# One QKV value chunk of 512 columns, a longer warm-up, wider statistics products, and a value load moved behind the shift row's

## The diff under test

The value chunks at places 2 and 3 become one pass: their items share a start, each item multiplies 128 positions with 512 columns of weights, and its result is written and stored as 8 heads instead of 4. The third value chunk stays at 256 columns. So there are 40 items instead of 48. A third place for split weights (in the buffer of the attention's low parts) takes the place of the second in rotation, and both chunks of the pair are split during the three first items of the chunk ahead. The first warm-up has 16 products instead of 10. The statistics products have 128 columns (the two of before, repeated 64 times) instead of 2, in all three uses of the helper. Head 1's loads of q and k stand in the third value chunk. In attention the load of the values three heads ahead stands behind the denominators' store and load and the shift row's load, and no longer ahead of them.

```diff
@@ -103,7 +103,8 @@
         for b in range(QT):
             ins = [i for i, p in enumerate(SAME_PAIRS) if p[1] == b]
             for n, i in enumerate(ins):
-                mm = pe.matmul(self.sums(at)[:, b, :], self.same[:, i, :], self.parts[:, SAME_PAIRS[i][0], :],
+                parts = self.parts[:, SAME_PAIRS[i][0]:SAME_PAIRS[i][0] + 1, :]
+                mm = pe.matmul(self.ps[:, at + 2 * b:at + 2 * b + P], self.same[:, i, :], parts.broadcast_to([P, D, 2]),
                                start=(n == 0), stop=(n == len(ins) - 1))
...
-ITEMS_STORED = 2 * 2 * CT + 3 * NT
+ITEMS_STORED = 2 * 2 * CT + 2 * NT
...
     FIRST = MT
+    PAIR = (2, 3)
+    SLOT = (1, 2, 0, 1, 2, 0, 1, 0, 1)
     items, starts = [], []
     for ci, (kind, part) in enumerate(CHUNKS):
+        if ci == PAIR[1]:
+            starts.append(starts[PAIR[0]])
+            continue
         starts.append(len(items))
         items += [(ci, h, m) for h in range(2) for m in range(MT)] if kind != "v" else [(ci, c, None) for c in range(NT)]
+
+    def next_splits(ci, n):
+        if ci == 1:
+            return (((2, range(0, 4)),), ((2, range(4, 6)), (3, range(0, 2))), ((3, range(2, 6)),))[n] if n < QT else ()
+        after_ci = PAIR[1] + 1 if ci == PAIR[0] else ci + 1
+        return ((after_ci, range(2 * n, 2 * n + 2)),) if ci > 0 and n < QT and after_ci < len(CHUNKS) else ()
+
+    bank = lambda s: s if s < 2 * FIRST else (s - len(items)) % 6
+    def freed(ci):
+        before = [c for c in range(ci) if SLOT[c] == SLOT[ci]][-1:]
+        return [c for c in range(len(CHUNKS)) if c > before[0] and starts[c] > starts[before[0]]][0] if before else None
     ITEMS = att.QKV_ITEMS = len(items)
...
-    WARM = (10, 4, 6)
+    WARM = (16, 4, 6)
-    HEAD_LOADS_AT = [*range(starts[2] + 2, starts[2] + 8), *range(starts[3] + 4, starts[5], 2), *range(starts[5], starts[5] + 6)]
+    HEAD_LOADS_AT = [*range(starts[2] + 2, starts[2] + 8), *range(starts[4], starts[4] + 6), *range(starts[5], starts[5] + 6)]
...
-        wh, wl = split[:, 0, :, :, :], split[:, 1, :, :, :]
+        third = att.pl[:, :, :].rearrange("p r n -> p (r n)")[:, 0:2 * CT * CW].rearrange("p (a t n) -> p a t n", a=2, t=CT)
+        wh, wl = ([split[:, a, 0, :, :], split[:, a, 1, :, :], third[:, a, :, :]] for a in range(2))
...
-                if s == starts[ci] and ci + 2 < len(CHUNKS):
-                    sp.wait_ge(wl_done, CT * (ci + 1))
-                    load_w(sp, ci + 2)
+                for cn in range(2, len(CHUNKS)):
+                    if (s == starts[cn - 2] if cn - 2 != PAIR[1] else s == starts[PAIR[1]]):
+                        sp.wait_ge(wl_done, CT * (cn - 1))
+                        load_w(sp, cn)
...
                 else:
-                    sp.dma_start(v_scr[part * VH:(part + 1) * VH, :, a, :].rearrange("g p e -> p g e"),
-                                 f(ob[:, r, 0:2 * CW]).rearrange("p (g e) -> p g e", g=VH)).then_inc(stored[r], 16)
+                    heads = VH * (2 if ci in PAIR else 1)
+                    sp.dma_start(v_scr[part * VH:part * VH + heads, :, a, :].rearrange("g p e -> p g e"),
+                                 f(ob[:, r, 0:2 * D * heads]).rearrange("p (g e) -> p g e", g=heads)).then_inc(stored[r], 16)
...
             def split_weights(ci, ts=range(CT)):
                 act.wait_ge(w_loaded[ci % 2], 16 * ((ci + 1) // 2))
-                if ci >= 2:
-                    act.wait_ge(mm_done, starts[ci - 1])
+                if freed(ci) is not None:
+                    act.wait_ge(mm_done, starts[freed(ci)])
                 for t in ts:
                     split_weight(ci, t)
...
                     b = (0 if kind == "q" else CT) + part * MT + m
                 else:
-                    dst = ob[:, r, 0:2 * CW].rearrange("p (g k e) -> p g k e", g=VH, k=2)[:, :, 1, :]
-                    act.activation(dst, ps[:, s % BANKS, 0:CW].rearrange("p (g e) -> p g e", g=VH), ACT.Copy).then_inc(hi_done, 1)
-                if s - starts[ci] < QT and 1 <= ci < len(CHUNKS) - 1:
-                    split_weights(ci + 1, range(2 * (s - starts[ci]), 2 * (s - starts[ci]) + 2))
+                    heads = VH * (2 if ci in PAIR else 1)
+                    dst = ob[:, r, 0:2 * D * heads].rearrange("p (g k e) -> p g k e", g=heads, k=2)[:, :, 1, :]
+                    act.activation(dst, ps[:, bank(s), 0:D * heads].rearrange("p (g e) -> p g e", g=heads), ACT.Copy).then_inc(hi_done, 1)
+                for cn, ts in next_splits(ci, s - starts[ci]):
+                    split_weights(cn, ts)
...
-                r, w = s % BANKS, 1 - ci % 2
+                r, w = bank(s), SLOT[ci]
                 for k in terms:
-                    xx, ww = ((xh, wh), (xh, wl), (xl, wh))[k]
+                    xx, of = ((xh, 0), (xh, 1), (xl, 0))[k]
+                    ww = (wh, wl)[of][w]
                     first, last = (t == 0 and k == 0), (t == CT - 1 and k == 2)
                     if m is not None:
-                        mm = pe.matmul(ps[:, r, :], ww[:, w, t, m * P:(m + 1) * P], xx[:, t, a, :], start=first, stop=last)
+                        mm = pe.matmul(ps[:, r, :], ww[:, t, m * P:(m + 1) * P], xx[:, t, a, :], start=first, stop=last)
                     else:
                         h, n = divmod(a * P, HALF)
-                        mm = pe.matmul(ps[:, r, 0:CW], xx[:, t, h, n:n + P], ww[:, w, t, :], start=first, stop=last)
+                        cols, out_of = (split[:, of, :, t, :], ps[:, r, :]) if ci in PAIR else (ww[:, t, :], ps[:, r, 0:CW])
+                        mm = pe.matmul(out_of, xx[:, t, h, n:n + P], cols, start=first, stop=last)
...
             for s in range(2 * FIRST, ITEMS):
                 if s in starts:
-                    pe.wait_ge(wl_done, CT * (items[s][0] + 1))
-                if s >= BANKS:
-                    pe.wait_ge(lo_done, s - BANKS + 1)
+                    pe.wait_ge(wl_done, CT * (items[s][0] + (2 if items[s][0] == PAIR[0] else 1)))
+                before = [p for p in range(s) if bank(p) == bank(s)][-1:]
+                if before:
+                    pe.wait_ge(lo_done, before[0] + 1)
...
@@ -682,8 +707,6 @@
                 if g + HB < HEADS:
                     sp.wait_ge(scores_done, after(i, ST, r * NT + NT - 1))
                     attention_loads(sp, att, qk_scr, g + HB, r)
-                    sp.wait_ge(pv_done, after(i, 2 * ST, 2 * (r * NT + NT) - 1))
-                    v_load(sp, att, v_scr, g + HB, r)
                 if g < HEADS - 1:
                     sp.wait_ge(sums_out, 2 * g + 2 + 2 * HB)
                     sp.dma_start(den_scr[g:g + 1, :], den[g % 2]).then_inc(den_stored[g % 2], 16)
@@ -691,6 +714,9 @@
                     sp.dma_start(den_t[:, g % 2, :], den_scr[g].rearrange("(p c) -> p c", p=P)).then_inc(den_loaded, 16)
                     if g + 2 < HEADS:
                         shift_load(sp, att, g + 2)
+                    if g + HB < HEADS:
+                        sp.wait_ge(pv_done, after(i, 2 * ST, 2 * (r * NT + NT) - 1))
+                        v_load(sp, att, v_scr, g + HB, r)
```

More of the change, by code:

```diff
@@ L342, in qkv_stage @@
             ts = slice(k * QT, (k + 1) * QT)
-            groups.append(GroupStats(mv[:, ts, :], same, mean[:, ts], rstd[:, ts], small[:, k, :, :], parts[:, k, :, :], ps_g[:, k * P:(k + 1) * P],
+            groups.append(GroupStats(mv[:, ts, :], same, mean[:, ts], rstd[:, ts], small[:, k, :, :], parts[:, k, :, :], ps_g[:, k * 2 * P:(k + 1) * 2 * P],
                                      (sem(f"q_dve_ready{k}"), sem(f"q_pe_done{k}"), sem(f"q_act_done{k}"))))
@@ L429, in split_weight @@
             def split_weight(ci, t):
-                act.activation(wh[:, 1 - ci % 2, t, :], wst[:, ci % 2, t, :], ACT.Copy, scale=rstd[:, t:t + 1]).then_inc(wh_done, 1)
+                act.activation(wh[SLOT[ci]][:, t, :], wst[:, ci % 2, t, :], ACT.Copy, scale=rstd[:, t:t + 1]).then_inc(wh_done, 1)
             def split_weights(ci, ts=range(CT)):
                 act.wait_ge(w_loaded[ci % 2], 16 * ((ci + 1) // 2))
-                if ci >= 2:
-                    act.wait_ge(mm_done, starts[ci - 1])
+                if freed(ci) is not None:
+                    act.wait_ge(mm_done, starts[freed(ci)])
                 for t in ts:
@@ L476, in _ @@
                     b = (0 if kind == "q" else CT) + part * MT + m
-                    act.activation(ob[:, r, 0:HALF], ps[:, s % BANKS, :], ACT.Identity, bias=bias[:, b:b + 1]).then_inc(hi_done, 1)
+                    act.activation(ob[:, r, 0:HALF], ps[:, bank(s), :], ACT.Identity, bias=bias[:, b:b + 1]).then_inc(hi_done, 1)
                 else:
-                    dst = ob[:, r, 0:2 * CW].rearrange("p (g k e) -> p g k e", g=VH, k=2)[:, :, 1, :]
-                    act.activation(dst, ps[:, s % BANKS, 0:CW].rearrange("p (g e) -> p g e", g=VH), ACT.Copy).then_inc(hi_done, 1)
-                if s - starts[ci] < QT and 1 <= ci < len(CHUNKS) - 1:
```

(16 more changed lines are left out.)

## The program it belongs to

```
x = x + conv(gn(x))     # layer 0: attention over 1024 positions, 12 heads of 64
x = x + fft_layer(gn(x))  # layer 1: rfft2, two block-diagonal complex layers, irfft2

def gn(v):              # groups of 24 channels, over channels and positions
    g = v.reshape(B_, 32, C_ // 32, H_, W_)
    return ((g - mean(g)) / sqrt(var(g) + 1e-5)).reshape(v.shape)

def conv(x):            # x: (8, 768, 32, 32) float32
    t = x.reshape(B, C, N).transpose(0, 2, 1)
    qkv = t @ w_qkv + b_qkv                     # 768 -> 3 * 768
    q, k, v = split into 12 heads of 64
    attn = softmax((q @ k.T) * 64 ** -0.5)
    o = attn @ v
    return (o @ w_proj + b_proj) as (B, C, H, W)
```

## Where the time went without the edit

| | |
|---|---|
| times of 3 runs | 616.84, 618.21 and 684.06 us, median 618.21 |
| profiled execution | 616.61 us, span 614.6 us of its slowest core (the others from 609.9) |
| TensorE matmuls busy | 594.2 us, 97% of the span |
| weight loads (beside the matmuls) | 494.2 us, 80% |
| VectorE, ScalarE, GpSimd busy | 439.9 us (72%), 380.1 us (62%), 125.0 us (20%) |
| chain that ended last | PE 79%, DVE 9%, ACT 5%, issue 3%, DMA 3% |
| QKV matmuls (L587 and L590) | up to 178 us |

### Its profile

One profiled execution on the slowest core, in us unless ns is written; L12 is line 12 of the kernel. 1 busy time (PEld: TensorE's weight loads), 2 busy tenths in 40 slices (PEclk: granted clock), 3 DMA queues, 4 the chain that ended last, 5 costly groups with the idle time before them and its releaser, 6 DMA issues.

```text
span 614.6 us, 8810 instructions; the slowest of 8 cores (609.9 to 614.6 us)
## 1 busy us (share of the span) xinstructions
PE 594.2 (97%) x3175; PEld 494.2 (80%) x3175; DVE 439.9 (72%) x635; ACT 380.1 (62%) x618; POOL 125.0 (20%) x148
## 2 busy tenths in 40 slices
PE   6999999999999999999999999999998999999996
PEld 5789999888886777777777777777777878899996
DVE  4764334544457898898898898895696977987777
ACT  2554222223258888988988988889852036874772
POOL 3100000000030202211211110011083415945005
PEclk9899999999999999999999999999999899999999
DMA  8276988773247954745764672500044017123002
GB/s 230 84 204 206 268 215 240 210 214 136 109 147 192 223 118 104 176 91 143 165 130 116 142 140 86 119 19 18 19 134 162 0 32 206 30 74 123 1 2 102
DMA packets 62018, 78.87 MB, mean 128 GB/s; under 512 B 10100, under 2 KB 44788, under 8 KB 61848
## 3 DMA queue, kind: packets, MB, share of 16 engines
q1 hardware_dynamic: 60104, 72.89, 45.1%
q0 software_dynamic: 1872, 5.43, 2.9%
HBM read 51.96 MB, written 26.29 MB: 127 GB/s over the span
## 4 chain that ended last, share of the span: by engine, by line
PE 79%; DVE 9%; ACT 5%; issue 3%; DMA 3%; SPq 0%; DVEq 0%; ACTq 0%
PE a_ps L587 16%; PE a_ps L590 8%; PE a_ps_m L192 7%; PE a_ps L720 6%; PE a_ps L722 6%; PE a_ps L721 6%; PE a_ps L238 6%; PE a_ps L239 6%; PE p_ps L1069 6%; PE f_ps_b L1278 3%; PE f_ps_f L1241 3%; PE f_ps_i L1300 2%; PE f_ps_a L1259 2%; ACT x L249 1%; DMA o_raw<-in_x 1%
## 5 line engine op out<-in xcount | busy, mean ns | idle before, releaser
L226 DVE TENSOR_REDUCE a_mx<-a_ps_m 128x1 fp32r<-128x1024 f32 x96 | 117.0, 1218 | 30.4 <-PE a_ps_m L192 29.4
L266 DVE TENSOR_TENSOR a_pl<-x,xt 128x1024 fp32r<-128x1024 f32 x96 | 117.8, 1227 | 18.6 <-ACT xt L257 17.7
L249 ACT ACTIVATE x<-a_ps 128x1024 f32<-128x1024 f32 x96 | 97.6, 1017 | 22.1 <-PE a_ps L239 18.6
L257 ACT ACTIVATE xt<-x 128x1024 fp32r<-128x1024 f32 x96 | 101.7, 1059 | 2.7
L587 PE MATMUL a_ps<-vd,xt 128*128 128x512 f32 x288 | 88.1, 394 | 0.0
L238 PE MATMUL a_ps<-a_q,a_k 128*128 128x512 f32 x192 | 75.8, 395 | 1.0 <-ACT x L249 0.9
L720 PE MATMUL a_ps<-xt,vd 128*128 128x512 f32 x192 | 76.0, 396 | 0.5 <-ACT x L284 0.5
L722 PE MATMUL a_ps<-a_pl,vd 128*128 128x512 f32 x192 | 75.6, 394 | 0.0
L721 PE MATMUL a_ps<-xt,vd 128*64 128x512 f32 x192 | 75.6, 394 | 0.0
L239 PE MATMUL a_ps<-a_q,a_k 128*128 128x512 f32 x192 | 75.2, 392 | 0.0
L587 PEld LDWEIGHTS a_ps<-vd,xt 128*128 128x128 f32 x288 | 54.5, 191 | 11.9 <-issue 0.3
(11 more groups left out here) (177 smaller groups left out, 1029.9 us busy)
## 6 DMA issues: line engine op xcount, KB each, us to landing
qk_scr<-x SPq DMA_DIRECT2D x24, 512.0 KB, 3.5
a_q<-qk_scr SPq DMA_DIRECT2D x36, 256.0 KB, 6.0
a_k<-qk_scr SPq DMA_DIRECT2D x36, 256.0 KB, 6.4
wp<-in_L_conv_w_qkv SPq DMA_DIRECT2D x8, 768.0 KB, 8.0
v_scr<-x SPq DMA_DIRECT2D x24, 256.0 KB, 4.3
vd<-v_scr SPq DMA_DIRECT2D x12, 512.0 KB, 8.4
w_scr<-xt POOLq DMA_DIRECT2D x8, 509.2 KB, 4.5
rb<-rec_scr SPq DMA_DIRECT2D x12, 256.0 KB, 3.6
```

What stands on the lines that cost most here:

```text
L226: dve.reduce_max(att.mx[:, r, c:c + 1], att.ps_m[:, :], axis=AX.X).then_inc(att.max_read, 1)
L249: act.activation(att.prob[:, s % RP, :], att.ps_s[:, s % RS, :], ACT.Exp, scale=1 / math.sqrt(D)).then_inc(att.exp_done, 1)
L257: act.activation(att.ph[:, s % RP, :], att.prob[:, s % RP, :], ACT.Copy).then_inc(att.hi_done, 1)
L266: dve.tensor_tensor(att.pl[:, w, :], att.prob[:, w, :], f(att.ph[:, w, :]), ALU.subtract).then_inc(att.lo_done, 1)
```

## Expected

TensorE, busy 97% of the span, was taken to bound the kernel. 617.5 us less 2.2 for the value pair, less 0.5 for the start, plus 0.2, gave 615.0 us, range 612.3 to 618.3.

## Timing with the edit

Change in run time: -0.51%.

The changed kernel took 614.56 us (median of 6 runs) against 617.75 us for the kernel before (6 runs): ratio 0.9949, 95% interval [0.9929, 0.9969], so about 3 us less. The forecast was 615.0 us. (One of the six times of each kernel was disturbed and lies over 50 us higher; all ratios, and the medians given for the experiments, leave such times out.)

The account below looks back on a forecast made before the run.

Parts of the forecast that it names:

- The value pair: QKV value chunks: 288 matmuls at 0.116 us become 144 at 0.217 us, 2.2 us less, all on TensorE's path.
- A stall ahead of the wide chunk for the second chunk's weights: QKV: splits of both chunks must end within the k chunk, expected just in time, a stall of 0 to 0.5 us.
- The start: Warm-up and statistics: denser work may keep the clock up, 1.5 us gained at a bit over half, else 1 lost; mean 0.5.
- The six added products: Warm-up: six more products overrun the free 1 us before the statistics by 1.7 us, or by 0.3 at full rate.
- The wider statistics products: Statistics at the start: 128 columns cost nothing extra, 222 ns against 250 for 2 columns, as the weight load paces them.
- The moved load in attention: Attention: no matmul waits for a load of the shift row or of values, so off the path, 0 us.

## Afterwards

### Why the prediction was right, and which terms were off

The change was forecast to take the kernel from about 617.5 to 615.0 us and took it to 614.6 us (617.75 before, ratio 0.9949 [0.9929, 0.9969]). The direction and the size were right. The cause has two main parts. Computing two value chunks in one pass of 512 columns shortened the value chunks from 52.2 to 50.3 us on every core; with that undone and all else kept, the kernel took 615.94 us against 613.96 us of the whole change in the same session. And 16 warm-up products instead of 10 kept TensorE at 2.4 GHz from 13 to 20 us, where it had fallen to 1.2 GHz; with the warm-up and the statistics products of before and all else kept, it took 616.18 us.

In the mean over the cores of the two profiles, before and after, the first main matmul came 1.2 us earlier, the value chunks saved 1.9 us and attention 0.9 us, while 0.5 us was lost ahead of the value chunks and 0.3 us behind them: 3.1 us by the start of the projection.

- **The value pair, forecast at 2.2 us: mechanism right, size 0.3 too large.** The term came from counting matmuls in a stretch of 10 us (86 of 256 columns, 46 of 512), which gave 116 and 217 ns. Such a count takes in the matmuls that had begun before the stretch and still ran in it (one lasts 283 or 389 ns), so both costs came out too small. From first start to first start, 288 matmuls of 256 columns took 34.6 us, 120 ns each, and 144 of 512 columns 32.7 us, 227 ns each: 1.9 us. The Trainium skill, "TensorE: Matmul & The Clock Gate", Back-to-back issue gap, lists 262 cycles for 256 columns and 518 for 512 at 2.4 GHz, as the isolated gap of a matmul. By these, two narrow matmuls cost only 6 cycles more than a wide one, and 144 pairs would save 0.4 us, an estimate from that page. The trace disagrees, with 2 x 120 against 227 ns and 1.9 us measured.
- **A stall ahead of the wide chunk for the second chunk's weights, forecast at 0 to 0.5 us: 0, but the same amount was lost in another way.** The splits ended in time. What the forecast did not see were two costs around the pair. The k chunk ahead, whose split weights now stand in the buffer of the attention's low parts, took 16.86 us instead of 16.32 us on all 32 cores of the four profiles with the pair, its matmuls 234 ns apart instead of 227. That the place of the weights does it is inferred, since no other chunk of that kernel became slower; no run moved them alone, and the reason is open. And behind the pair, in the third value chunk, where the loads of head 1 were moved, ScalarE waits for its stores to land; TensorE lost 0.2 to 0.3 us by it in the mean in three profiles and 0.9 us in the fourth, with the pair alone.
- **The start, forecast at 0.5 us in the mean (1.5 gained at a bit over half, else 1 lost): direction right, size too small, and the chances wrong.** Over six kernels with 16 warm-up products the clock was up for the last six on 48 cores of 48; over four with 10 and statistics products of 2 columns, on 4 of 32. The first value matmul started at 52.5 us in the mean with 16 and at 53.8 us with 10, so 1.3 us earlier. The forecast counted six products at half rate as saved (1.3 us) and took them for the first main matmuls; on the slowest core there were twelve, the last six of the warm-up (2.91 us before, 1.61 us after) and the first six main ones (2.56 and 1.54 us), against which stands the wait of 0.5 us for the second half's statistics that it did not foresee. Leaving the start's part out cost 2.2 us of time and 1.5 us in the mean over the cores by the start of the projection; the difference lies within the spread of the stages behind, which is 5 us between cores. The latest cores lose more than the mean: with 10 products the gap before the statistics is as long as the input is late (3.0 us on two cores of that run), and these cores run at half rate besides.
- **The six added products were to delay the statistics by 0.3 or 1.7 us.** They did so only in part: sixteen products ended between 11.1 and 13.2 us, as the clock came up on the way, and on five of the eight cores of the changed kernel TensorE still waited for VectorE behind them.
- **The wider statistics products, forecast as free: right.** Seven take 0.99 us instead of 0.94. They are not what holds the clock: alone they did so from the first statistics on for three cores of eight, and the longer warm-up did it without them on all eight.
- **The moved load in attention, forecast at 0: wrong in its reason.** The forecast said that no matmul waits for a shift row. That held on the slowest core, which the page shows, and not on the fourth: 1.3 us, given as "issue" because no releaser is named. With the value load ahead of the denominators' store 10 cores of 40 had such a gap, of 0.2 to 2.0 us; with the new order 2 of 48, of 0.4 and 0.6 us. Alone the move gave 0.9989 [0.9962, 1.0016], which is not told from nothing.

A further effect was in no term: exponentials at the start of attention wait for the last QKV stores, for 1.3 us or for about 3 us. The long wait leaves TensorE idle for 0.6 to 1.0 us, and attention lasts 261.0 to 261.7 us on such cores instead of 260.1. It stood on 4 cores of 8 before, on 24 of 56 over all profiles without the pair, and on none of the 32 with it, so it belongs to what the pair is worth. Why the stores land sooner with the pair is not settled; no run isolated it.

The forecast's total was close partly by luck: a pair term 0.3 us too large and 0.8 us lost around the pair stood against a start term that was too small and 0.9 us in attention that had been put at 0.

### What to carry to other kernels

Idle time ahead of a dependent stage can cost twice, once as the gap and once as a fallen clock behind it: try to fill it up to the latest core's data. The length of the gap alone does not decide, though: behind 16 products the clock held on a core with a gap of 1.3 us, and behind 10 it fell on two cores with gaps of 0.3 us; what does decide is not shown here. A buffer that is free is not for that reason as fast: matmuls with weights in the borrowed one started 3% further apart, with no wait to show for it. Read a short change's stages on all cores, not on the profiled slowest one; a stall on another core is a stall of the metric in the next run. Where parts are worth 0.1 to 0.4%, leave one out of the whole and run it beside the whole on the same chip; across sessions the kernel before moved by 2 us, as much as the largest part.

### What the hardware showed

The granted clock of the profile can read 1.00 in a stretch where matmuls run at half rate: on a core with statistics products of 128 columns alone it read 1.00 from 5 to 20 us, while four products of 512 columns took 2.02 us there (1.15 at full rate). It is to be trusted only where durations agree.

On every core ten warm-up products took 3.9 to 4.6 us, where six take 1.6 us at full rate, with 1.00 in the column. The Trainium skill, "TensorE: Matmul & The Clock Gate", Part 1, says that "the default state is throttled, and activity releases the throttle". It also warns that such clock events have been seen to be unreliable. This case agrees with both.

Matmuls of 512 columns whose weights stood in the borrowed buffer started 234 ns apart and lasted 397 ns, those of the same shape with weights in the other places 227 and 389 ns, on every core with the pair. The reason is open.

A small DMA issued behind large ones in a queue can take long: on one core of the kernel before, 9.4 us passed from the issue of the 4 KB store of the denominators, behind seven loads of 256 to 512 KB, to the next issue, which waits for it; after the change, behind six loads of 256 KB and with the value load behind it, 5.0 us.
